# Head-rolled q, k and v: copied between partitions by transfers in place of three projections per layer

**Profile.** The page is one execution under the profiler, slowest core; times in us unless marked ns, Lnnn a source line. Parts: engine busy times, 40 slices in busy tenths (PEclk is TensorE's granted clock), DMA queues, the critical chain, the costliest instruction groups (busy, mean ns, idle before and its releaser), DMA issues.

```text
span 1690.7 us, 20584 instructions
## 1 busy us (share of the span) xinstructions
PE 1557.8 (92%) x6382; PEld 1018.7 (60%) x6382; DVE 1148.5 (68%) x1222; ACT 1079.3 (64%) x2541; POOL 329.8 (20%) x253
## 2 busy tenths in 40 slices
PE   6999999999998999999999999976669999999998
PEld 5767666565555566555655665542236667766676
DVE  3333552593898389528995799449969976697682
ACT  7445646747667667676576767575566857765652
POOL 0001000101001001100000101017763333333331
PEclk9999999999999999999999999996799999999999
DMA  6733342242333232323332323133222334433435
GB/s 220 264 121 123 97 156 93 88 160 82 108 124 98 76 101 75 93 79 114 118 98 71 114 92 103 36 109 117 66 71 93 126 125 132 127 116 130 144 108 159
DMA packets 101095, 191.47 MB, mean 113 GB/s; under 512 B 12343, under 2 KB 56204, under 8 KB 99692
## 3 DMA queue, kind: packets, MB, share of 16 engines
q1 hardware_dynamic: 96444, 180.78, 33.4%
q0 software_dynamic: 4544, 9.38, 1.6%
HBM read 165.28 MB, written 30.03 MB: 116 GB/s over the span
## 4 chain that ended last, share of the span: by engine, by line
PE 39%; issue 26%; DVE 15%; ACT 11%; POOL 6%; DMA 1%; SPq 0%; POOLq 0%; ACTq 0%; DVEq 0%
PE bank L1231 7%; PE bank L1219 4%; PE bank L1221 4%; PE bank L1220 4%; POOL ytok L959 4%; PE bank L1372 4%; DVE TA L997 3%; DVE AM L1001 3%; PE bank L1392 3%; ACT ROWS L775 3%; PE bank L1309 3%; PE bank L1398 2%; POOL RSTD L942 2%; PE bank L1315 2%; DVE SH L1098 2%
## 5 line engine op out<-in xcount | busy, mean ns | idle before, releaser
L942 POOL TENSOR_TENSOR RSTD<-SS,power_half 128x4 f32<-128x4 f32 x96 | 123.3, 1285 | 990.8 <-ACT ROWS L775 990.6
L1098 DVE TENSOR_TENSOR SH<-SH,bank 128x512 f32<-128x512 f32 x256 | 173.1, 683 | 191.7 <-ACT SH L766 129.3
L1219 PE MATMUL bank<-NH,GU 128*128 128x512 f32 x512 | 269.1, 526 | 2.2 <-ACT SH L766 1.2
L1231 PE MATMUL bank<-SH,WD 128*128 128x512 f32 x512 | 265.4, 600 | 0.0
L1372 PE MATMUL bank<-XS,WQ 128*128 128x512 f32 x384 | 194.8, 632 | 32.2 <-ACT QK L865 26.2
L997 DVE TENSOR_TENSOR TA<-QK 128x2048 f32<-128x2048 f32 x96 | 219.9, 2290 | 1.6
L766 ACT ACTIVATE SH<-bank 128x512 f32<-128x512 f32 x256 | 152.1, 601 | 104.1 <-PE bank L1221 102.0
L1221 PE MATMUL bank<-NL,GU 128*128 128x512 f32 x512 | 205.3, 401 | 0.0
L1220 PE MATMUL bank<-NH,GU 128*128 128x512 f32 x512 | 204.5, 399 | 0.0
L775 ACT ACTIVATE ROWS<-bank,root_eps 128x128 f32<-128x128 f32 x384 | 135.7, 367 | 97.2 <-PE bank L1309 90.3
L1001 DVE TENSOR_TENSOR AM<-AM,TA 128x1024 f32<-128x1024 f32 x128 | 152.2, 1219 | 0.8
(11 more groups left out here) (197 smaller groups left out, 2578.6 us busy)
## 6 DMA issues: line engine op xcount, KB each, us to landing
GU<-halves SPq DMA_DIRECT2D x112, 512.0 KB, 4.0
GU<-in_w_gu SPq DMA_DIRECT2D x39, 512.0 KB
WD<-in_w_d SPq DMA_DIRECT2D x128, 128.0 KB, 2.1
WQ<-ready_w SPq DMA_DIRECT2D x32, 384.0 KB
WD<-in_w_d SPq DMA_DIRECT2D x39, 256.0 KB
halves<-GU SPq DMA_DIRECT2D x8, 1024.0 KB, 6.3
FC<-ready_w SPq DMA_DIRECT2D x32, 256.0 KB
MP<-in_w_mproj SPq DMA_DIRECT2D x32, 256.0 KB
```

The source lines that it names most:

```text
L1098: dve.tensor_tensor(SH[:, g % 4, :], SH[:, g % 4, :], banks[2 + g % 2][:], ALU.mult).then_inc(h_ready, 1)
L1219: pe.matmul(out, w_hi, x_hi, start=True, stop=False)
L1231: pe.matmul(banks[4][:], WD1[:, slot, :], SH[:, g % 4, :], start=first, stop=last).then_inc(down_done, 1)
```

**Old kernel.**

| | before |
|---|---|
| median time of 3 runs | 1692.34 us |
| profiled execution: own time / span of its profile | 1692.55 us / 1690.7 us |
| TensorE (PE) busy | 1557.8 us, 92% |
| VectorE (DVE) busy | 1148.5 us, 68% |
| ScalarE (ACT) busy | 1079.3 us, 64% |
| GpSimd (POOL) busy | 329.8 us, 20% |
| DMA queue of the transfers from SyncE | 180.78 MB, 33.4% of 16 engines |
| mean granted TensorE clock | 0.974 |

**Computes.**

```python
def _to_quaternion(x):                       # x: [B, S, H, HD]
    p1 = jnp.diff(x, axis=1, prepend=x[:, :1])
    p2 = jnp.roll(x, 1, axis=2)              # heads rolled by one
    p3 = jnp.cos(x)
    return jnp.stack([x, p1, p2, p3], axis=-1)

def _attention(x, aw, ab, pw, pb):           # 4 layers, each also with an MLP
    qkv = (x @ aw + ab).reshape(B, S, H, 3 * HD)
    q, k, v = jnp.split(qkv, 3, axis=-1)
    qk = _hamilton(_to_quaternion(q), _to_quaternion(k))
    qkv_p = _hamilton(qk, _to_quaternion(v))
    f = jnp.fft.fftn(qkv_p, axes=(-3, -2))
    out = jnp.fft.ifftn(f * _spectral_filter(S), axes=(-3, -2)).real
    a = out[..., 0] * (1.0 + 0.1 * _modulation(S))
    return a.reshape(B, S, E) @ pw + pb
```

**Change tried.** The weights hold three projections per layer in place of six. After q, k and v are evicted, four SyncE transfers of each layer pass copy them within SBUF to the partitions 8 further on, with the last 8 partitions wrapped to the front. The first product step on VectorE waits for these copies; the differences wait for the third projection. Each projection takes one PSUM bank, 6 and 7 in turn. The planner has a step `roll`, new lengths for the steps touched, and other urgency constants, so that the orders of the engines differ. The rest of the diff renumbers bias columns and states some semaphore counts by key.

```diff
-VIEWS = 6
+VIEWS = 3
+HEAD = 8
 ...
-    NORM0 = (-2.19, 4.0)
+    NORM0 = (-2.27, -55.8)
...
-    ATTN = (-15.1, 17.55)
-    NORM1 = (2.85, 41.5)
-    FFN2 = (25.4, -51.28)
-    NORM2 = (29.0, 55.31)
-    NORM3 = (-30.0, 5.75)
+    ATTN = (-7.31, 18.93)
+    NORM1 = (2.85, 60.26)
+    FFN2 = (67.27, -54.82)
+    NORM2 = (29.18, 38.61)
+    NORM3 = (-31.42, 13.09)
...
-    START = (20.0, 56.0)
-    LATENCY = 16.0
+    START = (35.92, 56.77)
+    LATENCY = -2.38
...
+                bank = "67"[j % 2]
                 step("views", (t, l, j), u + 0.1 * j,
-                     [(PE, 1.72, ("6", "7"), ("XS", "WQ") if j == 2 else (), (), -0.65),
-                      (ACT_, 1.2 if j != 1 else 1.9, (), ("6", "7"), also)], follows)
+                     [(PE, 0.86, (bank,), ("XS", "WQ") if j == 2 else ()),
+                      (ACT_, 0.6 if j != 2 else 1.2, (), (bank,), also)], follows)
+            step("roll", key, u, [(SP, 0.4)], [("views", (t, l, 2), ACT_)])
...
-                     [("ham", (t, l, i - 1), DVE, 0.0)] if i else [("cosines", key, ACT_), ("differences", key, DVE)])
+                     [("ham", (t, l, i - 1), DVE, 0.0)] if i else [("cosines", key, ACT_), ("differences", key, DVE), ("roll", key, SP, 5.0)])
...
-    LATE, PACE = 236.0, 2.67
+    LATE, PACE = 236.33, 2.81
...
+            elif name == "roll":
+                h, m = half_of[k], HEAD
+                sp.wait_ge(view_read, upto("views", k + (2,)))
+                for src, dst in ((QK[:, h, :, 0, :], QK[:, h, :, 2, :]), (V[:, h, 0, :], V[:, h, 2, :])):
+                    src, dst = own(src), own(dst)
+                    sp.dma_start(dst[m:P], src[0:P - m]).then_inc(rolled[h], 16)
+                    sp.dma_start(dst[0:m], src[P - m:P]).then_inc(rolled[h], 16)
...
-                for m in range(2):
-                    act.wait_ge(view_done, 2 * n + m + 1)
-                    act.activation(own(outs[2 * j + m]), banks[6 + m][:], ACT.Identity,
-                                   bias=BIAS[:, l, 2 * j + m:2 * j + m + 1]).then_inc(view_read, 1)
+                out = (QK[:, h, 0, 0, :], QK[:, h, 1, 0, :], V[:, h, 0, :])[j]
+                act.wait_ge(view_done, n + 1)
+                act.activation(own(out), banks[6 + j % 2][:], ACT.Identity, bias=BIAS[:, l, j:j + 1]).then_inc(view_read, 1)
...
             if i == 0:
                 dve.wait_ge(cos_done, upto("cosines", key))
+                dve.wait_ge(rolled[h], 16 * 4 * rolled_no[key])
...
-                for i in range(2):
-                    bank_free(pe, 6 + i, name, k)
-                    a = (2 * j + i) * P
-                    pe.matmul(banks[6 + i][:], WQ[:, a:a + P], XS[:], start=True, stop=True).then_inc(view_done, 1)
+                bank = 6 + j % 2
+                bank_free(pe, bank, name, k)
+                pe.matmul(banks[bank][:], WQ[:, j * P:(j + 1) * P], XS[:], start=True, stop=True).then_inc(view_done, 1)
```

More of the change, by code:

```diff
@@ L191, in schedule @@
     EARLY = 60.0
-    NORM0 = (-2.19, 4.0)
+    NORM0 = (-2.27, -55.8)
     KEYS = (3.09, 9.4)
     KV_SUM = 13.5
-    QUERY = (15.0, 28.77)
-    ATTN = (-15.1, 17.55)
-    NORM1 = (2.85, 41.5)
-    FFN2 = (25.4, -51.28)
-    NORM2 = (29.0, 55.31)
-    NORM3 = (-30.0, 5.75)
+    QUERY = (15.0, 36.79)
+    ATTN = (-7.31, 18.93)
[3 more added lines that the diff above has]
+    NORM3 = (-31.42, 13.09)
     for t in range(TILES):
@@ L276, in schedule @@
                     follows.append(("views", (t, l, j - 1), PE))
-                also = [("views", (t - 1, l, 1), ACT_)] if t and j == 1 else []
+                also = [("views", (t - 1, l, 2), ACT_)] if t and j == 2 else []
+                bank = "67"[j % 2]
                 step("views", (t, l, j), u + 0.1 * j,
-                     [(PE, 1.72, ("6", "7"), ("XS", "WQ") if j == 2 else (), (), -0.65),
-                      (ACT_, 1.2 if j != 1 else 1.9, (), ("6", "7"), also)], follows)
+                     [(PE, 0.86, (bank,), ("XS", "WQ") if j == 2 else ()),
+                      (ACT_, 0.6 if j != 2 else 1.2, (), (bank,), also)], follows)
+            step("roll", key, u, [(SP, 0.4)], [("views", (t, l, 2), ACT_)])
             step("turns", key, u + 0.4, [(ACT_, 1.65)], [("views", (t, l, 2), ACT_)])
-            step("differences", key, u + 0.4, [(DVE, 1.75)], [("views", (t, l, 1), ACT_)])
+            step("differences", key, u + 0.4, [(DVE, 1.75)], [("views", (t, l, 2), ACT_)])
             step("round", key, u + 0.5, [(ACT_, 1.65, ("TURNS",))], [("turns", key, ACT_)])
@@ L356, in walk, with before @@
             yield name, key, self.rank[name, key]
-    def before(self, engine, names):
+    def before(self, engine, names, also=lambda name, key: True):
         last, out = None, {}
         for name, key, _ in self.walk(engine):
-            if name in names:
+            if name in names and also(name, key):
                 out[name, key] = last
@@ L399, in program @@
     LC = sb("LC", [P, LAYERS, 16])
-    BIAS = sb("BIAS", [P, LAYERS, 10])
+    BIAS = sb("BIAS", [P, LAYERS, VIEWS + 4])
     EDGE = sb("EDGE", [P, LAYERS, 3, 1])
@@ L507, in program @@
     view_done, view_read, edge_kept, edge_done = (sem(n) for n in ("view_done", "view_read", "edge_kept", "edge_done"))
+    rolled = [sem(f"rolled{i}") for i in range(HALVES)]
     turns_done, diff_done, rounded, reduced, cos_done = (
@@ L574, in program @@
     USERS_7 = ("prep", "keys", "query", "ffn2", "views", "proj", "fc_a", "mproj")
-    before_in = {6: order.before("PE", USERS_6), 7: order.before("PE", USERS_7)}
+    before_in = {6: order.before("PE", USERS_6, lambda name, key: name != "views" or key[2] != 1),
+                 7: order.before("PE", USERS_7, lambda name, key: name != "views" or key[2] == 1)}
     EMPTIED = {"prep": (prep_scaled, 1), "keys": (kv_biased, 2), "kv_sum": (kvs_copied, 1), "query": (q_copied, 1),
-               "ffn2": (h2_ready, 1), "ffn2_down": (yf_ready, 1), "logits": (logits_copied, 1), "views": (view_read, 2),
+               "ffn2": (h2_ready, 1), "ffn2_down": (yf_ready, 1), "logits": (logits_copied, 1), "views": (view_read, 1),
                "freq": (gained, 1), "proj": (proj_added, 1), "fc_a": (gelu_done, 4), "mproj": (mlp_added, 1)}
@@ L587, in program @@
     kept = {key[0:2]: i + 1 for i, key in enumerate(key for key in order.keys["views"]
-                                                    if key[2] == 1 and key[0] % HALVES == 0)}
-    edge_no = {key[0:2]: i + 1 for i, key in enumerate(key for key in order.keys["views"] if key[2] == 1)}
+                                                    if key[2] == 2 and key[0] % HALVES == 0)}
+    edge_no = {key[0:2]: i + 1 for i, key in enumerate(key for key in order.keys["views"] if key[2] == 2)}
+    rolled_no = {key: holders[half_of[key]].index(key) + 1 for key in order.keys["roll"]}
     def count_before(engine, names, counted):
@@ L675, in _ @@
                 if earlier("load_q", k):
-                    sp.wait_ge(view_done, 2 * upto("views", earlier("load_q", k) + (2,)))
+                    sp.wait_ge(view_done, upto("views", earlier("load_q", k) + (2,)))
                 sp.dma_start(WQ[:], ready_w[k[1]][:, 0:VIEWS * P]).then_inc(q_loaded, 16)
@@ L815, in _ @@
                         if kind == "A":
-                            act.wait_ge(view_done, 2 * upto("views", tuple(key) + (2,)))
+                            act.wait_ge(view_done, upto("views", tuple(key) + (2,)))
                         else:
@@ L860, in _ @@
                         act.wait_ge(ham, HAM * (number[earlier_there((t, l))] + 1))
-                outs = [QK[:, h, 0, 0, :], QK[:, h, 1, 0, :], V[:, h, 0, :],
-                        QK[:, h, 0, 2, :], QK[:, h, 1, 2, :], V[:, h, 2, :]]
-                for m in range(2):
-                    act.wait_ge(view_done, 2 * n + m + 1)
-                    act.activation(own(outs[2 * j + m]), banks[6 + m][:], ACT.Identity,
-                                   bias=BIAS[:, l, 2 * j + m:2 * j + m + 1]).then_inc(view_read, 1)
-                if j == 1:
+                out = (QK[:, h, 0, 0, :], QK[:, h, 1, 0, :], V[:, h, 0, :])[j]
+                act.wait_ge(view_done, n + 1)
+                act.activation(own(out), banks[6 + j % 2][:], ACT.Identity, bias=BIAS[:, l, j:j + 1]).then_inc(view_read, 1)
+                if j == 2:
                     if second:
@@ L873, in _ @@
                     else:
-                        act.wait_ge(view_read, 2 * n + 1)
+                        act.wait_ge(view_read, n + 1)
                         act.activation(EDGE[:, l, 0:2, :], QK[:, h, :, 0, TILE:TILE + 1], ACT.Copy)
@@ L880, in _ @@
                 h = half_of[k]
-                act.wait_ge(view_read, 2 * upto("views", k + (2,)))
+                act.wait_ge(view_read, upto("views", k + (2,)))
                 act.activation(own(QK[:, h, :, 3, :]), own(QK[:, h, :, 0, :]), ACT.Identity, bias=quarter[:],
@@ L887, in _ @@
                 h = half_of[k]
-                act.wait_ge(turns_done, n + 1)
```

(22 more changed lines are left out.)

**Outcome.** The kernel now needs 3.5% less time.

The changed kernel takes 1633.55 us (median of 4 runs, 1629.52 to 1636.26) against 1693.08 us before, a ratio of 0.9646 with a 95% interval of 0.9622 to 0.9669: 59.5 us less. The profiled execution took 1633.69 us and its span is 1631.9 us.

What follows compares the result with a forecast made beforehand. The prediction took TensorE to bound the first and last stages, and routing and scatter the middle: 50.8 + 22.6 = 73 us gained, about 13 taken back, so 1692 - 60 = 1632 us, with 1610 to 1665 us 8 times in 10.

Steps and rivals of the forecast that it cites:

- half of the projections' busy time in the first and last stages, 73 us: First and last stages, TensorE: half of the projections' 101.7 and 45.2 us busy time goes, saving 73 us.
- ScalarE's 67 us of evictions: ScalarE: three evictions fewer per layer pass, 96 x 0.695 = 67 us, off the bound but helpful to waits.
- about 13 us are taken back: Deducted from 73 us: VectorE's unchanged work must fit in less time, and normalisation waits open as TensorE's filler shrinks.
- 50.8 us come from the first stage and 22.6 from the last: Split of the 73 us of TensorE's projection time saved between the two stages that TensorE bounds.
- matmuls taken out of the scatter's stage shorten little: Middle stage lasts as long as routing and GpSimd's scatter; the 24 us of matmuls removed there count as nothing.
- the rolls are mostly hidden: 128 transfers, some 25 MB, 5 to 6 us per roll, mostly hidden since the first product step already awaits cosines.
- the strongest rival: Rolls delay expert loads on SyncE, products delay VectorE: 96 us lost against 73, about 1715 us; slower by over 0.2%: 0.07.

**Why the prediction's time held, and which step of it did not.**

The prediction said 1632 us, and 1633.55 us were measured. The main cause of the 59.5 us is the removed work of three projections per layer pass, on TensorE and on ScalarE together: with the matmuls and the evictions both put back (each issued twice, in the changed kernel's order), the kernel takes 1688.59 us, 55 us more, although the rolls, the new urgencies and the smaller weight loads stay. But that the sum came out was partly luck, because its main step was mis-sized. In what follows the first stage runs from the start to the scatter's first transfer, the scatter's stage from there to the first load of scattered rows, and the last stage to the end.

- **Step: half of the projections' busy time in the first and last stages, 73 us, is had because TensorE bounds them.** This step failed as a price. With the matmuls alone put back into the changed kernel TensorE is busy 65.8 us more, and the time rises by 41 us. With the same matmuls cut to 8 columns in the kernel before, in its own order, the projections' own records in the first and last stages shrink by 59.8 us, TensorE's busy time there by 47.1 us, and the two stages by only 22.8 us. A TensorE that is busy 94% of the first stage (1075 of 1138 us) still waits there: its waits for ScalarE and VectorE add up to 56 us before and 70 us after the change. And in an order planned around its projections a cut can turn into a wait: in one place 1.37 us were cut and 1.28 us of waiting for VectorE stood in their stead.
- **Step: ScalarE's 67 us of evictions are off the bound, and only help with waits.** In the old order that nearly holds: cutting them to 8 columns took 32.7 us off ScalarE and 4 us off the time. In the new order it does not: putting them back cost 29.5 us, and TensorE's waits for the evictions of q and k rose from 11.7 to 25.7 us. Their price depends on the order around them.
- **Step: about 13 us are taken back, because VectorE's unchanged work must fit and waits for normalisations open.** The sum was right to take something back, but the waits for normalisations did not open where TensorE bounds: its waits for normalised rows in the first and last stages were 30.3 us before and 25.5 after; they grew only in the scatter's stage, from 3.1 to 20.9. And the sum had no term for the orders being planned anew. Each against the kernel before measured beside it, cutting both steps in the old order gave 20 us; letting the planner know the shorter lengths gave 31; the whole change planned from the old urgencies gave 49 (1644.85 us); the new urgencies brought it to 59.5. The 18 us between 31 and 49 are not taken apart: the cut steps still hold both engines for a while, and the changed kernel uses single banks in turn and smaller loads. Nor was the kernel before run with the new urgencies.
- **Step: 50.8 us come from the first stage and 22.6 from the last.** In the changed kernel the first stage is 6.1 us shorter and the last 65.0 us: 21 layer passes and not 18 end in the first, 7 and not 10 in the last. With the matmuls alone cut, in the old order, the two stages gave 14.0 and 8.8 us.
- **Step: matmuls taken out of the scatter's stage shorten little.** That held: with the matmuls cut in the old order this stage took 119.9 us where it had taken 118.5. In the changed kernel it is 12.3 us longer, with four passes ending in it as before; why is not shown.
- **Step: the rolls are mostly hidden; the strongest rival is that SyncE's queue stalls behind them, ahead of the expert weight loads.** The step held, and the stall did not come. With the roll transfers left out of 30 of 32 passes the kernel took 1636.88 us, no less than with them, and in the changed kernel's trace the first product step's waits end with the cosines. SyncE stood 140.1 us at the rolls' wait for the evictions, but no wait of TensorE for a load of expert weights is in the trace.

The Trainium skill, "Perfetto Trace Analysis", section "Identifying the Most-Contended Engine", says that the busy share of matmuls is not a good measure of how close a kernel is to TensorE's roofline. No run here measures that distance; what they show is that the busy share, 92% before, did not price the removal: of 48.6 us of busy time taken away in the old order 22 us came off the time.

**What to carry to other kernels.**

Work taken from an engine that is busy 94% of a stage is worth its time only if what stands next in that engine's order is ready: here 20 us came from cutting the work of TensorE and ScalarE where it stood, 31 once the orders were planned anew, 49 with the whole change and 59.5 with new urgencies. Price a removed step by putting it back into the new kernel and by cutting it from the old one, and set each beside the busy time that it moved: for the same matmuls the two gave 41 us for 65.8 us of TensorE's busy time, and 22 for 48.6. Two steps that hand over through a bank can overlap: matmuls and evictions put back cost 41 and 29.5 us singly, 55 together. A copy between partitions by transfers was a good trade for a projection here, where the consumer already waited longer for another operand.

**What was not expected of the hardware.**

Some 25 MB of copies between partitions, in 128 transfers on a queue of 198 MB, cost no time that could be seen (1633.55 us with them, 1636.88 us with 30 of 32 passes' left out). And a matmul of 8 columns does not shrink with its columns: four records took 0.51 us where those of 512 columns took 1.88 us, 27% of the time for 1.6% of the columns. The four weight loads beside them took 0.53 us; that these set the time is a reading of this row and was not tested. An eviction on ScalarE shrank as little: 0.27 us for 8 columns and 0.70 us for 512.
